# Layer-norm stages regrouped: input norms ahead of the projections, and three norm applications shared between VectorE and GpSimd

**Trace summary.** How to read it: one execution, slowest core, us unless ns; L and a number is a source line. 1 busy time by engine, 2 the same in 40 slices (tenths; PEclk the granted TensorE clock), 3 DMA queues, 4 the chain that set the end, 5 groups by cost and what they waited for, 6 DMA issues and landing times.

```text
span 7311.4 us, 58129 instructions; the slowest of 8 cores (7287.7 to 7311.4 us)
## 1 busy us (share of the span) xinstructions
PE 5211.5 (71%) x20384; PEld 1877.6 (26%) x20384; DVE 1358.6 (19%) x2028; ACT 1131.7 (15%) x1953; POOL 713.2 (10%) x1048
## 2 busy tenths in 40 slices
PE   2567369719626769874876986588698749886985
PEld 0123124304312213321222432122133212222432
DVE  1442000000002521003433001233300022223001
ACT  0001011101102300001420000354000025530000
POOL 1441000000000030002003001000300020003002
PEclk9668689959867779996887998788799969987998
DMA  7223852492685514434331432532144342232432
GB/s 107 64 69 66 105 79 50 78 107 53 96 97 142 125 61 138 130 104 127 92 102 59 144 116 78 142 74 79 56 136 124 104 118 62 62 88 68 140 114 88
DMA packets 724677, 702.22 MB, mean 96 GB/s; under 512 B 287856, under 2 KB 664688, under 8 KB 713840
## 3 DMA queue, kind: packets, MB, share of 16 engines
q1 hardware_dynamic: 536944, 427.92, 21.4%
q0 software_dynamic: 27200, 102.76, 12.3%
q10 hardware_dynamic: 160256, 167.82, 7.5%
HBM read 742.45 MB, written 136.31 MB: 120 GB/s over the span
## 4 chain that ended last, share of the span: by engine, by line
PE 53%; DMA 17%; DVE 9%; another core or an unknown queue 8%; POOL 5%; issue 5%; SPq 2%; ACT 1%; DVEq 0%; ACTq 0%; POOLq 0%
PE pb L226 53%; DMA dbig<-dwc 6%; DVE rows_a L232 3%; POOL xbf L244 3%; DMA ubig<-uwc 3%; DMA wob<-woc 3%; DMA gbig<-gwc 2%; DVE t L232 2%; SPq L220 2%; POOL sq L244 2%; POOL y_all L244 1%; DMA qscr<-kstage 1%; DMA vscr<-kstage 1%; DVE ao_all L232 1%
## 5 line engine op out<-in xcount | busy, mean ns | idle before, releaser
L226 PE MATMUL pb<-xln,wres 128*128 128x512 bf16 x3072 | 703.3, 393 | 488.7 <-ACT kstage L238 379.3
L226 PE MATMUL pb<-h_all,dbig 128*128 128x512 bf16 x2816 | 671.1, 383 | 231.5 <-DMA dbig<-dwc 203.7
L232 DVE SCALAR_TENSOR_TENSOR sm<-pb,mask 128x512 f32<-128x512 f32 x512 | 346.5, 690 | 2504.8 <-PE pb L226 2501.6
L226 PE MATMUL pb<-z_all,gbig 128*128 128x512 bf16 x2816 | 641.7, 382 | 57.2 <-DMA gbig<-gwc 36.0
L226 PE MATMUL pb<-z_all,ubig 128*128 128x512 bf16 x2816 | 627.5, 379 | 39.1 <-DMA ubig<-uwc 38.3
L226 PE MATMUL pb<-qh,kh 128*128 128x512 bf16 x1280 | 537.9, 445 | 78.5 <-DMA qh<-qscr 75.9
L226 PE MATMUL pb<-wres,xln 128*128 128x512 bf16 x2048 | 453.3, 385 | 185.6 <-ACT kstage L238 185.6
L244 POOL CAST xbf<-ao_all 128x512 bf16<-128x512 f32 x128 | 78.0, 610 | 4808.5 <-DVE ao_all L232 4148.1
L226 PEld LDWEIGHTS pb<-xln,wres 128*128 128x128 bf16 x3072 | 308.0, 101 | 885.7 <-issue 549.8
L226 PE MATMUL pb<-pt,vh 128*128 128x512 bf16 x1280 | 501.9, 392 | 0.0
L226 PE MATMUL pb<-pt,ones_bf 128*1 128x512 bf16 x1280 | 489.2, 382 | 0.0
(11 more groups left out here) (56 smaller groups left out, 2802.5 us busy)
## 6 DMA issues: line engine op xcount, KB each, us to landing
gbig<-gwc SPq DMA_DIRECT2D x176, 512.0 KB, 4.7
ubig<-uwc SPq DMA_DIRECT2D x176, 512.0 KB, 5.0
dbig<-dwc ACTq DMA_DIRECT2D x352, 256.0 KB, 2.8
kh<-kscr SPq DMA_DIRECT2D x64, 1024.0 KB, 5.6
vh<-vscr SPq DMA_DIRECT2D x256, 256.0 KB, 6.7
xc<-xT SPq DMA_DIRECT2D x16, 2048.0 KB, 12.9
mask<-maskT SPq DMA_DIRECT2D x4, 8192.0 KB, 41.2
wob<-woc ACTq DMA_DIRECT2D x128, 256.0 KB, 2.7
```

Source lines behind the costliest of these rows:

```text
L226: return E.matmul(o, l, rr, start=st, stop=sp)
L232: return getattr(E, n)(*a, **k)
```

**Starting point.**

- time, median of 2 runs: 7533.98 us (7469.44 to 7598.52)
- time of the profiled execution: 7313.01 us
- its span, slowest core (core 3): 7311.4 us
- spans of the eight cores: 7287.7 to 7311.4 us
- PE busy (TensorE matmuls): 5211.5 us, 71%
- DVE busy (VectorE): 1358.6 us, 19%
- ACT busy (ScalarE): 1131.7 us, 15%
- POOL busy (GpSimd): 713.2 us, 10%
- mean granted TensorE clock, core 3: 0.847 of full speed

**Task.**

```python
# D = 2048, T = 4096, 16 heads, INTER = 5632, float32
def attn(x, Wq, Wk, Wv, Wo):
    q, k, v = (x @ W for W in (Wq, Wk, Wv))      # split in 16 heads
    scores = einsum('bthd,bshd->bhts', q, k)
    scores = scores * tril(ones(T, T))           # masked scores are 0, not -inf
    a = softmax(scores / T ** 0.5, axis=-1)
    return einsum('bhts,bshd->bthd', a, v) @ Wo

def ffn(x, gate_w, up_w, down_w, gate_s, up_s, down_s):
    g = (x @ gate_w.T) * gate_s
    u = (x @ up_w.T) * up_s
    return ((silu(g) * u) @ down_w.T) * down_s

x = x + layernorm(attn(layernorm(x)))
x = x + layernorm(ffn(layernorm(x)))
```

**Change tried.** It does three things.

1. LN1 runs to its end before the first K quarter. Both `wres` buffers now lie over the two `xc` buffers, and the first two weight loads wait for the end of LN1. In the K and Q projections the loop over output tiles is now the outer one.
2. In LN2, LN3 and LN4 ScalarE copies mean and reciprocal deviation from PSUM to SBUF (`mbs`, `rbs`). Even feature tiles are then applied by VectorE alone and odd ones by GpSimd alone, the residual addition included.
3. Some waits follow from that: VectorE and ScalarE wait for the last LN4 tile at the end of a token block, and the next mask load waits for GpSimd too.

```diff
+    c.mbs = A("mbs", [128, 512], F32, offset=o_tmp + 2 * 2048)
+    c.rbs = A("rbs", [128, 512], F32, offset=o_tmp + 3 * 2048)
...
-    c.wres = [A("wres0", [128, ND * 512], BF16, offset=o_aall),
-              A("wres1", [128, ND * 512], BF16, offset=o_w)]
+    c.wres = [A(f"wres{i}", [128, ND * 512], BF16, offset=o_w + i * 16384) for i in range(2)]
     c.xc = [A(f"xc{i}", [128, ND * CHA], F32, offset=o_w + i * 16384) for i in range(2)]
...
-    def emit_ln1_chunk(ch):
-        nonlocal ev_ln_bc_user, ev_rows_prev
+    for ch in range(NCHA):
...
+    ev_ln1_done = [ev_apply[-1], r.mark("pe"), r.mark("act")]
...
-    ev_wl_q0 = dma(c, "gpsimd", "qw0",
-                   c.wres[0][:].rearrange("p (i o) -> p i o", i=ND),
-                   wkq[:, :, 0:512])
-    for cc in range(8):
-        emit_ln1_chunk(2 * cc)
-        emit_ln1_chunk(2 * cc + 1)
-        for o in range(4):
-            proj_tile("kscr", o * 128, cc * 512,
...
-    qctr = 1
+    qctr = 0
...
-            if qctr == 1:
-                wl += W(ev_apply[NCHA - 2]) + list(ev_chunk_rd[0] or [])
+            if qctr == 0:
+                wl += list(ev_ln1_done)
+            elif qctr == 1:
+                wl += list(ev_ln1_done)
...
-                for cc in range(8):
-                    for o in range(4):
+                for o in range(4):
+                    for cc in range(8):
...
+        ev_me = sop(c, "copy", c.mbs[:], c.pb[6][:],
+                    waits=[ev_mbc2] + W(ev_exp_par[2]), inc=True)
+        ev_re = sop(c, "copy", c.rbs[:], c.pb[7][:],
+                    waits=[ev_rbc2] + W(ev_exp_par[3]), inc=True)
         ev_t1b = [None, None]
         ev_yw = []
         for j in range(ND):
             p_ = j % 2
-            et = vop(c, "tensor_sub", c.t1[p_][:],
-                     c.ao_all[:, j * 512:(j + 1) * 512], c.pb[6][:],
-                     waits=[ev_mbc2] + W(ev_t1b[p_], ev_exp_par[p_]), inc=True)
-            et2 = vop(c, "tensor_mul", c.t1[p_][:], c.t1[p_][:], c.pb[7][:],
-                      waits=[et, ev_rbc2], inc=True)
-            ey = pop(c, "tensor_add", c.y_all[:, j * 512:(j + 1) * 512],
-                     c.t1[p_][:], c.xc_own[:, j * 512:(j + 1) * 512],
-                     waits=[et2, ev_xc] + (W(*ev_y_war) if j == 0 else []),
-                     inc=True)
+            op = vop if j % 2 == 0 else pop
+            et = op(c, "tensor_sub", c.t1[p_][:],
+                    c.ao_all[:, j * 512:(j + 1) * 512], c.mbs[:],
+                    waits=[ev_me] + W(ev_t1b[p_], ev_exp_par[p_]), inc=True)
+            et2 = op(c, "tensor_mul", c.t1[p_][:], c.t1[p_][:], c.rbs[:],
+                     waits=[et, ev_re], inc=True)
+            ey = op(c, "tensor_add", c.y_all[:, j * 512:(j + 1) * 512],
+                    c.t1[p_][:], c.xc_own[:, j * 512:(j + 1) * 512],
+                    waits=[et2, ev_xc] + (W(*ev_y_war) if j == 0 else []),
+                    inc=True)
...
+            op = vop if j % 2 == 0 else pop
+            et = op(c, "tensor_sub", c.t1[p_][:],
+                    c.y_all[:, j * 512:(j + 1) * 512], c.mbs[:],
+                    waits=[ev_me3] + W(ev_t1b[p_]), inc=True)
+            ez = op(c, "tensor_mul", c.z_all[:, j * 512:(j + 1) * 512],
+                    c.t1[p_][:], c.rbs[:],
+                    waits=[et, ev_re3] + (W(ev_z_war) if j == 0 else []),
+                    inc=True)
...
-        ev_mask_war = [ev_hall_war, r.mark("dve")]
+        ev_mask_war = [ev_hall_war, r.mark("dve"), r.mark("pool")]
         ev_prev_ln4 = ev_outw[-1]
-        ev_exp_par = [ev_outw[-1]] * 4
+        ev_exp_par = [ev_outw[ND - 2], ev_outw[ND - 1],
+                      ev_outw[ND - 2], ev_outw[ND - 1]]
+        c.r.wait("vector", ev_outw[ND - 1])
+        c.r.wait("scalar", ev_outw[ND - 1])
```

More of the change, by code:

```diff
@@ L330, in record_program @@
     sq_user = (None, None)
-    ln1_state = {"sq_user": sq_user}
-    def emit_ln1_chunk(ch):
-        nonlocal ev_ln_bc_user, ev_rows_prev
+    for ch in range(NCHA):
         b = ch % 2
@@ L342, in emit_ln1_chunk @@
         tiles = [c.xc[b][:, j * CHA:(j + 1) * CHA] for j in range(ND)]
-        ev_mbc, ev_rbc, ev_rows1, ln1_state["sq_user"] = ln_stats(
+        ev_mbc, ev_rbc, ev_rows1, sq_user = ln_stats(
             c, tiles, CHA, sum_bank=4, sq_bank=5, mbc_bank=2, rbc_bank=3,
@@ L347, in emit_ln1_chunk @@
             war_bc=W(ev_ln_bc_user) + ([ev_ones] if ch == 0 else []),
-            sq_user_prev=ln1_state["sq_user"])
+            sq_user_prev=sq_user)
         ev_rows_prev = ev_rows1
-        ev_chunk_rd[b] = [r.mark("pe"), r.mark("act"), r.mark("pool")]
+        ev_chunk_rd[b] = [r.mark("pe"), r.mark("act")]
         last = None
@@ L375, in proj_tile @@
         for i in range(ND):
-            w = (list(wload) + W(ev_evac[bank])) if i == 0 else []
+            w = ([wload] + W(ev_evac[bank])) if i == 0 else []
             ev = mm(c, c.pb[bank][:], lhs_fn(i), rhs_fn(i),
@@ L385, in proj_tile @@
                               c.kstage[bank][:], waits=[eva])
-    wkq = d["wk"].ap().rearrange("(i p) o -> p i o", p=128)
-    ev_wl_q0 = dma(c, "gpsimd", "qw0",
-                   c.wres[0][:].rearrange("p (i o) -> p i o", i=ND),
-                   wkq[:, :, 0:512])
-    for cc in range(8):
-        emit_ln1_chunk(2 * cc)
-        emit_ln1_chunk(2 * cc + 1)
-        for o in range(4):
-            proj_tile("kscr", o * 128, cc * 512,
[L396 to L399, removed]
-    qctr = 1
+    qctr = 0
     cast_before = {"V": ("gwT", "gwc", "qb1"), "Q": ("uwT", "uwc", "qcw0")}
@@ L407, in record_program @@
         for qu in range(4):
-            if producer == "K" and qu == 0:
-                continue
             wb = qctr % 2
             wl = W(ev_wres_user[wb])
-            if qctr == 1:
-                wl += W(ev_apply[NCHA - 2]) + list(ev_chunk_rd[0] or [])
+            if qctr == 0:
+                wl += list(ev_ln1_done)
+            elif qctr == 1:
+                wl += list(ev_ln1_done)
             srcw = d[wname].ap().rearrange("(i p) o -> p i o", p=128)
@@ L423, in record_program @@
                                   lambda i, cc=cc: c.xln[:, i * T + cc * 512:i * T + cc * 512 + 512],
-                                  [ev_wl])
+                                  ev_wl)
             elif producer == "V":
@@ L429, in record_program @@
                               lambda i: c.wres[wb][:, i * 512:(i + 1) * 512],
-                              [ev_wl])
+                              ev_wl)
             else:
-                for cc in range(4):
-                    for o in range(4):
+                for o in range(4):
+                    for cc in range(4):
                         proj_tile("qscr", (qu * 4 + o) * 128, cc * 512,
@@ L498, in record_program @@
             if h < 2:
-                klw += W(ev_xcown_war)
+                klw += W(*ev_xcown_war) if isinstance(ev_xcown_war, list) else W(ev_xcown_war)
             ev_kh = dma(c, "sync", f"qk{bh}", c.kh[bh][:],
@@ L505, in record_program @@
             if h < 2:
-                vlw += W(ev_xcown_war)
+                vlw += W(*ev_xcown_war) if isinstance(ev_xcown_war, list) else W(ev_xcown_war)
             ev_vh = None
@@ L656, in record_program @@
                         c.ao_all[:, ot * 512:(ot + 1) * 512],
-                        c.pb[j][:], waits=[ev_oh] + W(ev_ao_war), inc=True)
+                        c.pb[j][:],
+                        waits=[ev_oh] + (W(*ev_ao_war) if isinstance(ev_ao_war, list)
+                                         else W(ev_ao_war)), inc=True)
                 ev_wo_evac[ot if oh == 0 else j] = e
@@ L665, in record_program @@
         xw = [ev_kh_user[0], ev_kh_user[1]]
-        xw += W(ev_xcown_war)
+        xw += W(*ev_xcown_war) if isinstance(ev_xcown_war, list) else W(ev_xcown_war)
         ev_xc = dma(c, "sync", "qxo", c.xc_own[:].rearrange("p (j t) -> p j t", j=ND),
@@ L703, in record_program @@
         ev_ln3_pe = r.mark("pe")
+        ev_me3 = sop(c, "copy", c.mbs[:], c.pb[6][:],
+                     waits=[ev_mbc3, ev_yw[2]], inc=True)
+        ev_re3 = sop(c, "copy", c.rbs[:], c.pb[7][:],
+                     waits=[ev_rbc3, ev_yw[3]], inc=True)
         ev_zw = []
@@ L830, in record_program @@
                 if og == 0 and j == 0:
-                    w += W(ev_ao_war)
+                    w += (W(*ev_ao_war) if isinstance(ev_ao_war, list)
+                          else W(ev_ao_war))
                 e = vop(c, "tensor_scalar_mul",
@@ L847, in record_program @@
             sq_user_prev=ln_sq_user)
+        ev_me4 = sop(c, "copy", c.mbs[:], c.pb[6][:],
+                     waits=[ev_mbc4] + W(ev_hstt[2]), inc=True)
+        ev_re4 = sop(c, "copy", c.rbs[:], c.pb[7][:],
+                     waits=[ev_rbc4] + W(ev_hstt[3]), inc=True)
         ev_t1b = [None, None]
@@ L851, in record_program @@
             p_ = j % 2
[L852 to L859, removed]
+            op = vop if j % 2 == 0 else pop
```

(8 more changed lines are left out.)

**Estimate beforehand.** It took a chunk buffer's cycle to bound LN1 and GpSimd's 24 operations to bound LN2 and LN4. Blocks losing about 80 us less phase A's 40 gave +40 us, half a per cent: 7570 us, range 7460 to 7690.

**Effect.** Change in run time: +0.98%.

| | before | after |
|---|---|---|
| time, median of all runs | 7520.38 us (10 runs) | 7527.6 us (11 runs) |
| ratio, undisturbed runs | | 1.0098, 95% interval 1.0076 to 1.0119 |
| profiled execution | 7313.01 us | 7400.37 us |
| its span | 7311.4 us | 7398.8 us (core 7) |
| DVE busy | 1358.6 us | 1479.3 us |

Both medians hold executions in which the cores of one die ran at a lower clock; the ratio goes by the others, called undisturbed here. The ratio is the result: 0.98% of 7320 us is about 72 us. The two profiled executions differ by 87.4 us in span.

What follows compares the result with a forecast made beforehand.

Steps and rivals of the forecast that it cites:

- LN3: In the token blocks, LN3 about breaks even: 16 operations on GpSimd against 32 on VectorE.
- Phase A: LN1 run to its end before the first K quarter: a gain of about 25 to 50 us, say 40.
- a pair of chunks: In LN1, a pair falls from 65.8 to about 46 us, bounded by a buffer's cycle; eight pairs save 160 us.
- the first quarter of the projections: After LN1, the first K quarter costs 8 x 15.6 = 125 us again.
- its weights: Weights of the first K quarter, no longer loaded ahead, are exposed for an estimated 25 us.
- The first chunk: At the start of LN1, it may land some 15 us sooner without the weight load beside it.
- The norms: LN2 and LN4 application: 10 us more each, twice in each of four blocks, all exposed.
- 24 operations at 1.3 us: GpSimd's share in LN2 or LN4: 31 us, 33 with gaps, copies about 1 us first, against 24 us before.
- +80 us for the norms: Token blocks: LN2, LN3 and LN4 together lose about 80 us.
- The way to the faster side: VectorE and GpSimd hold each other up less, and TensorE and loads let LN1 gain more: near 7460 us.
- The slow side: In the norms, contention stretches GpSimd's operations by half, 4 x 40 = 160 us more: near 7730 us.

**Why the prediction was right about the outcome and short on the loss.**

**The main cause.** The kernel became 1.0% slower (ratio 1.0098, 1.0076 to 1.0119) because GpSimd, with half of the tiles and beside a VectorE that reads both inputs from SBUF, sets the pace of the norms in the token blocks. It does three operations to a tile in LN2 and LN4, two in LN3, each in a step of 1.67 us. Its eight tiles in LN2 or LN4, 24 operations, last 40 us, where VectorE and GpSimd together had needed 24 us for all sixteen. Summed over the twelve norms of a core the application grew from 333.2 to 467.0 us, 133.8 us, and phase A gave 54.2 us back.

**What of it is turn-taking.** GpSimd's operation takes 1.26 us when VectorE is idle, shown by running LN4 on GpSimd alone, and 1.52 us beside a VectorE that has both inputs in SBUF. VectorE's takes 0.69 us alone and 1.56 us then. With VectorE's mean and deviation read from PSUM again, and nothing else changed, 49.5 of the 133.8 us came back and the ratio to before was 1.005 (1.000 to 1.010). VectorE's residual addition still has two SBUF inputs there and still takes turns, so that is not all of it.

An estimate of the whole: eight tiles took GpSimd 33.2 us with VectorE idle, and its work begins 2.0 us (LN2) or 3.3 us (LN4) behind the statistics. That makes LN2 35.3 and LN4 36.6 us instead of 42.9 and 44.2, 7.6 us each in eight norms. LN3 took 25.5 us with VectorE on PSUM instead of 29.7. Together about 78 us of the 133.8 are turns, and about 56 us are GpSimd's larger share and the copies, 0.7 us a norm. Phase A's 54 us would have paid for the 56, so by this estimate the whole loss of the kernel is turn-taking. No run had the full change without any turns.

In the other direction, the copies alone in the kernel before, with no work moved, cost 101.3 us in the norms, over 90 us of it beyond the wait for the copies. That is the price in another order of operations, and no part of the 133.8 us.

The Trainium skill, "SBUF — State Buffer", section "Who interferes with whom", states that a VectorE instruction with two SBUF inputs contends with a GpSimd instruction that reads SBUF, and that one with at most one SBUF input, outside VectorE's two-port modes, doesn't. The runs agree on both: 1.56 us against 0.69 us with only the second operand moved to PSUM. The page's section "SBUF: two separate sides" calls this an exclusive lock, held for the whole instruction by whichever starts first. Here a pair takes 1.67 us, less than 0.69 + 1.26 = 1.95 us, so about 0.3 us of the two do overlap as the profile counts them.

**Phase A: right, a little small.** The prediction put a gain of 25 to 50 us, say 40, on finishing the first norm ahead of the projections. It said a pair of chunks would fall from 65.8 to 46 us, bounded by a buffer's cycle; the trace shows 43.8 us, and a wait for the reload of the buffer. It charged 125 us for the first quarter of the projections, eight times the 15.6 us that a group of 64 matmuls had taken, and an estimated 25 us for its weights; the quarter took 112.7 us (482.8 to 595.5 us) and its weights 20.1 us (462.8 to 482.8 us). The first chunk arrived at 98.9 instead of 111.7 us, 12.8 us sooner where 15 were said. So its own terms, 160 - 125 - 25 + 15, add up to 25 us, and "say 40" was not worked out from them. In the traces the stretch from the first chunk to the end of the woven quarter, 534.0 us, became 363.8 us without the quarter: 170.2 - 112.7 - 20.1 + 12.8 = 50.2 us, and 4.0 us more came behind it. Phase A gained 54.2 us in the two profiles, and with this part alone the kernel took 7256.7 us in its one undisturbed execution, 58 to 61 us under the kernel before.

**The norms: the step that was mis-sized.** The prediction said that GpSimd does 24 operations at 1.3 us, 33 us with gaps and 34 with the copies, against 24 us before: 10 us more in each of LN2 and LN4. LN2 grew by 14.7 us (28.2 to 42.9) and LN4 by 14.8 us (29.4 to 44.2). Two errors stand in that term, and they work against each other. The rate was that of an addition beside VectorE operations with one input in PSUM; at its own pace GpSimd would have met it, 33.2 us for 24, but beside a VectorE with both inputs in SBUF they took 40 us. And the 24 us before left out the start of the norm, 3.7 us until the first multiplication, so that without turns the growth would have been about 7 us and not 10. That +80 us for the norms came as near as it did to 134 is partly luck.

**LN3: wrong.** It was said to break even at 16 operations on GpSimd against 32 on VectorE. It grew by 4.5 us (25.2 to 29.7), 18 us over the blocks; with VectorE reading PSUM it took 25.5 us, 0.3 us from before. So here nearly the whole difference is turn-taking.

**The sum and the rivals.** +80 - 40 = +40 us was forecast, half a per cent. Measured in the profiles: 133.8 - 54.2 = 79.6 us, and 87.4 us of span; 0.98% by the timed runs. The way to the faster side rested on the engines holding each other up less than GpSimd's duration suggests; they do so more. The slow side, operations stretched by half for 160 us more, was the right mechanism at too high a price: GpSimd's were stretched by a fifth (1.26 to 1.52 us), and VectorE's, which had slack, by more than double.

**Left open.** Some 8 us of the span lie in neither part. Over the eight cores the time behind phase A, the norms left out, was 4735.5 us before and 4743.9 us after, and neither part of the change shows it alone: 4734.2 us with phase A changed alone, and with the norms changed alone 4735.4 us on cores 0 to 3, against 4736.0 us there before. Each is one execution, with cores 14 to 30 us apart, so it may be scatter. TensorE's waits for the first tiles of V, 190.4 us before and 223.6 us after, are no part of it: two of the three begin ahead of LN4's application and hold its growth, 14.8 us each.

**What to carry to other kernels.**

Before moving elementwise work from VectorE to GpSimd, ask where VectorE's operands lie: beside a working GpSimd, a two-input operation with one operand in PSUM ran in 0.69 us and with both in SBUF in 1.56 us. Copying a PSUM operand to SBUF so that both engines can read it therefore slows both; copy it for GpSimd and leave VectorE on PSUM. That alone took 49.5 us off the norms here. An operation of VectorE that keeps two SBUF inputs, as the residual addition, still takes turns. A share for GpSimd is worth it only if its own operations, here 1.26 us against 0.69 us, end before VectorE's remaining ones; half and half doesn't, and a smaller share wasn't tried.

**What the runs showed of the hardware that was not expected.**

The views give TensorE's granted clock in the first norm as 1.00 after and 0.68 before, over whole stages:

```profile
99.00:463.00 364.00, 218.88 (x576) 56.30 (x576) 224.29 (x592) 14.60 (x33) 234.52 (x512) 1.00 0.31 84
```
```profile
112.00:646.00 534.00, 332.59 (x1091) 109.94 (x1092) 229.39 (x592) 32.95 (x65) 235.70 (x513) 0.68 0.28 69
```

The first line is the kernel after, the second the kernel before; behind the window and its length stand the busy times of TensorE, weight loads, VectorE, ScalarE and GpSimd, then the clock, the DMA share and GB/s. The 1.00 after isn't to be believed. The durations of one and the same matmul of the statistics show it (count, minimum, median and maximum in ns):

```profile
L226 PE MATMUL pb<-xbf,ones_bf x7: 269/269/276, 379.2 to 383.9; 128*1 128x256 bf16 x7
L226 PE MATMUL pb<-xbf,ones_bf x25: 369/372/421, 384.8 to 410.9; 128*1 128x256 bf16 x25
```
```profile
L227 PE MATMUL pb<-xbf,ones_bf x256: 369/372/421, 99.5 to 444.0; 128*1 128x256 bf16 x128
```

```profile
L227 PE MATMUL pb<-xln,wres x11: 380/634/634, 482.8 to 487.0; 128*128 128x512 bf16 x11
```
```profile
L227 PE MATMUL pb<-xln,wres x503: 379/379/379, 487.6 to 596.0; 128*128 128x512 bf16 x168
```

The clock rose once the projections ran in a row, after 33.78 us in which TensorE stood idle, and stayed up through the quarter. Before, each group of 64 began that way anew after 13.51 us of idling, and took 15.57 us; eight groups are 124.6 us, and the same 512 matmuls in a row took 112.7 us.

So the higher mean clock of the kernel after (0.862 against 0.847) comes from the unrecorded stretch. An estimate that counts the time ahead of the first record at the lower level in both gives 0.829 after and 0.835 before. Where a profile starts with small matmuls, compare the duration of a matmul with its duration at a recorded level before believing the clock.
